# Thirty unread transposes of the identity among TensorE's first waits, in a chain of cross-attention layers

## The chip, the cores and the metric

The kernel runs on one core of one Trainium2 chip. The metric is the device time of one execution in microseconds (us), as the median of several runs; lower is better.

## The reference

Eight sequences `x` of 128 tokens by 256 features pass through four layers that attend to a context `ctx` of the same shape. L0 is attention of `x` on `ctx` and an MLP. L1 has `x` as queries, and as keys and values `ctx` and `x` together. L2 attends twice with 16 heads of width 128 and has an MLP with exact GELU. L3 is self-attention, cross-attention and an MLP. L0, cut to what matters here:

```python
x = layer_norm(hidden_states, ln1_w, ln1_b)
q = (x @ q_w + q_b).reshape(B, LQ, H, HD).transpose(0, 2, 1, 3)
k = (encoder_hidden_states @ k_w + k_b).reshape(B, LK, H, HD).transpose(0, 2, 1, 3)
v = (encoder_hidden_states @ v_w + v_b).reshape(B, LK, H, HD).transpose(0, 2, 1, 3)
attn = softmax(where(mask, q @ k.T * scale, mask_value))
hidden = (attn @ v).reshape(B, LQ, D) @ cproj_w + cproj_b + residual
```

## The kernel before

Everything stays in SBUF between the layers; all arithmetic is float32, some of it split into high and low parts. The work is cut into four streams of two sequences (`NS` = 4, `SB` = 2). Each of the five engines has its own program, written out by hand, and they wait for one another by named semaphores (`s["..."]`). For L0 and L1 (stage A) and for the MLP of L2 with L3 (stage C) the order is a hand-written list of steps, `ORDER_ONE` and `ORDER_TWO` (L395 and L434), which every engine walks through, each doing its own part of a step; the heads of L2 (stage B) lie between them in a loop over turns (L781).

The change touches the beginning of TensorE's program. Its steps there, by name, with the stream they serve:

- `cols` (L768 to L774): after `ident_made` and `cols_loaded`, two transposes turn the 218 rows of biases and scales, `raw`, into columns; VectorE copies them out and prepares them (L1087 to L1104).
- `ctx 0 5` (`features`, L503 to L511, named L510 in the trace): four transposes of the context of stream 0; ScalarE copies them to `ctxT_all`.
- `k L0 0 0 1` (`keys`, L547, through `by_features`, L518): after `w_k0_loaded`, the keys of stream 0. It is four matmuls of float32 operands in the program; each shows as two records in the trace. ScalarE copies them four times, biased and masked by parity, to `A kT` (L1186).
- `turn_in L0 in 0 3` and `ctx 1 2` (L510): transposes of the normalised `A xn` of stream 0, which GpSimd makes (L1427), and of the context of stream 1; ScalarE makes `A hT` and `ctxT_all` of them.
- `q L0 0 4` (`queries`, L541) and `k L0 1 0 7`, both by L518: queries of stream 0, which VectorE copies to `A qT` (L842), and keys of stream 1.
- `scores 0` (L613): the first scores, which need `q_drained` and `k_drained`; VectorE applies the mask (L931), takes the minima (L938), and ScalarE the exponentials (L1266). VectorE sums them (L943), and GpSimd divides (L1473).

VectorE's own order has the statistics of all four streams of `x` (L870, L873, L880) ahead of the copy of the first queries. The transposes write the banks 1, 5, 3 and 2 of PSUM; banks 6 and 7 are first used later. SyncE issues the loads one behind the other (L1681 to L1717): `cols`, context and `x` of stream 0, the weights of keys, values and queries of L0, and then the rest.

Of the kernel before, what the change touches and what calls it, by code (L numbers as in the profile page):

```python
# [12 lines left out]
P = 128  # L13
# [72 lines left out]

LO_ON_POOL = {(2, 0), (2, 2)}
KEY_BIASES = {"L0": ("L0_k_b", 0), "L1": ("L1_k_b", 0), "L3s": ("L3_b_qkv", 2), "L3c": ("L3_b_kv", 0)}


class Signal:
# [102 lines left out]
class Memory:  # L194
    def __init__(self, nc, ctx):
        def sb(name, shape, dtype=F32, where=ctx):
            return where.enter_context(nc.sbuf_tensor(name, shape, dtype))

        self.psum = ctx.enter_context(nc.psum_tensor("psum", [P, 8, BANK], F32))
        self.ident, self.of_head = sb("ident", [P, P]), sb("of_head", [P, HC])  # L200
        self.parity, self.bk_parity = sb("parity", [P, 2]), sb("bk_parity", [P, len(KEY_BIASES), C, 2])
        self.cols = sb("cols", [P, NCOL])
# [113 lines left out]
    def bank(self, k):  # L316
        return self.psum[:, k, :]
# [20 lines left out]
class Layer:  # L338


    def __init__(self, m, name):
# [17 lines left out]
        else:  # L359
            kv, b = w["L3_w_kv"], col["L3_b_kv"]  # L360
            self.wq, self.wk, self.wv, self.wo = w["L3_w_q"], kv[:, :, 0:D], kv[:, :, D:2 * D], w["L3_w_co"]
            self.bq, self.bv, self.row = col["L3_b_q"], b[:, 2:4], "L3_b_co"
        self.bk = m.bk_parity[:, list(KEY_BIASES).index(name), :, :]
        self.slots = [self.part.slots[n] for n in SLOTS[name]]
# [108 lines left out]
def layers_of(m, *names):  # L473
    return {name: Layer(m, name) for name in names}


def units_one(m):
    l0, l1 = Layer(m, "L0"), Layer(m, "L1")
    return [u for ly in (l0, l1) for k in range(NS) for u in ly.steps[k]]
# [8 lines left out]
def tensor_program(nc, m, s, d):  # L488
    pe, bank = nc.tensor, m.bank
    held = {}  # L490

    def claim(k, signal, event):

        if k in held:
            last, what = held[k]
            pe.wait_ge(s[last].sem, s[last].at(what))
        held[k] = (signal, event)

    def wait_features(event):
        on = "features_act" if d.engine[event] == "ACT" else "features_dve"  # L500
        pe.wait_ge(s[on].sem, s[on].at(event))

    def features(event, src, k, e):  # L503
# [6 lines left out]
                i = pe.transpose(bank(k)[:, (c * SB + b) * P:(c * SB + b + 1) * P], src[:, b, c * P:(c + 1) * P], m.ident[:, :])  # L510
        i.then_inc(s["turned"].sem, s["turned"].mark(event))  # L511

    def by_features(event, signal, drain, wt, src, o, k):
        claim(d.take(event, k), drain, event)
        k = d.bank[event]
        for n in range(2):
            for c in range(C):
                i = pe.matmul(bank(k)[:, n * T:(n + 1) * T], wt[:, c, (o + n) * P:(o + n + 1) * P], src[:, c, :], start=c == 0, stop=c == C - 1)  # L518
        i.then_inc(s[signal].sem, s[signal].mark(event))
# [3 lines left out]
    def once(signal, value):  # L523

        if signal not in loaded:
            loaded.add(signal)
            pe.wait_ge(s[signal].sem, value)

    def stage(st, part, layers, units):
# [9 lines left out]
                features(event, part.xn[k], z, "parts" if of == "mlp" else "ACT")  # L539

        def queries(name, k, z):  # L541
            wait_features((name, "in", k))
            if st == "A":
                once("w_q0_loaded" if name == "L0" else "w_one_loaded", 16)
            by_features((name, "q", k), "q_projected", "q_drained", layers[name].wq, part.hT[k], 0, z)

        def keys(name, k, src, z):  # L547
            if st == "C":
                once("w_c_loaded", 16 * (NP_ - 2))
            if st == "A":  # L550
                once("w_k0_loaded" if name == "L0" else "w_one_loaded", 16)
            if name == "L0":
                wait_features(("ctx", k))
            elif name == "L3s" or src == 1:
                wait_features((name, "in", k))
            by_features((name, "k", k, src), "k_projected", "k_drained", layers[name].wk, layers[name].sources(m, k)[src], 0, z)
# [96 lines left out]
        def do(what, *a):  # L653
# [3 lines left out]
            elif what == "turn_in":  # L657
                turn_in(*a)
            elif what == "q":
                queries(*a)  # L660
            elif what == "k":
                keys(*a)
            elif what == "v":
                values(*a)
            elif what == "up":
                up(*a)
            elif what == "down":
                down(*a)
            elif what == "scores":
                scores(*a)  # L670
            elif what == "turn":
                turn(*a)
            elif what == "weigh":
                weigh(*a)
            elif what == "project":
                project(*a)
            elif what == "keys_of":
                project_heads(1, "k", a[0])
            elif what == "values_of":
                values_ahead(1, a[0])  # L680
            elif what == "queries_of":
                project_heads(1, "q", 0, a)
            elif what == "output":
                output(2, NP_ - 1, a[0], a[0])
# [81 lines left out]


    pe.wait_ge(s["ident_made"].sem, s["ident_made"].at("ident"))  # L768
    pe.wait_ge(s["cols_loaded"].sem, 32)
    for k in range(2):  # L770
        n = min(P, NCOL - k * P)
        i = pe.transpose(bank(1)[:, k * P:k * P + n], m.col_rows[0:n, k, :], m.ident[0:n, 0:n])
    i.then_inc(s["cols_turned"].sem, s["cols_turned"].mark("cols"))
    held[1] = ("cols_made", "cols")  # L774

    one = stage("A", m.A, layers_of(m, "L0", "L1"), units_one(m))
    two = stage("C", m.Cs, layers_of(m, "L3s", "L3c"), units_two(m))
# [56 lines left out]
def vector_program(nc, m, s, d):  # L834
# [262 lines left out]
    def parities():  # L1097
# [3 lines left out]
        dve.wait_ge(s["parity_made"].sem, s["parity_made"].at("parity"))  # L1101
        for n, (name, first) in enumerate(KEY_BIASES.values()):
            for z in range(2):
# [668 lines left out]
def build(nc, known):  # L1772
    ins = {n: nc.dram_tensor(f"in_{n}", shape, INPUT_TYPES.get(n, F32), kind="ExternalInput").ap() for n, shape in INPUTS.items()}
    out = nc.dram_tensor("out_0", (B, S, D), F32, kind="ExternalOutput").ap()
    with ExitStack() as ctx:
        m, s, d = Memory(nc, ctx), Signals(nc, ctx, known), Drains()
        tensor_program(nc, m, s, d)
        vector_program(nc, m, s, d)
        scalar_program(nc, m, s, d)
        gpsimd_program(nc, m, s, d)  # L1780
        sync_program(nc, m, s, d, ins, out)
        return s.table()
# [30 lines left out]
```

## Time and profile before

| | |
|---|---|
| median of 3 runs | 1071.72 us (1071.56, 1071.72, 1073.53) |
| the profiled execution, its own time | 1073.25 us |
| its span, first to last instruction | 1072.0 us, mean granted TensorE clock 0.997 |
| TensorE (PE) busy | 1030.7 us, 96% |
| VectorE, ScalarE, GpSimd busy | 720.2, 596.1, 602.4 us |
| TensorE's part of the chain that ended last | 71% |

The profiled execution is 1.53 us above the median of the runs; times inside it are counted from its first instruction. PE is TensorE's matmul (transposes are matmuls by the identity too), PEld its loading of weights, DVE VectorE, ACT ScalarE, POOL GpSimd, SP the engine that issues the loads here. A granted clock of 1.00 is 2.4 GHz, and 0.50 is 1.2 GHz. Since each engine works through a fixed order, a wait ends when the last of its conditions is met, and the question at the beginning is which engine's condition that is.

### The profile page before, as it was taken

The page shows a single profiled execution, that of the slowest core. Times are in us where ns is not written, and L with a number is a line of the kernel's source. Part 1 is how long each engine was busy: PE and PEld are TensorE (multiplying, and loading weights), DVE is VectorE, ACT ScalarE, POOL GpSimd, SP SyncE. Part 2 cuts the span into 40 slices and gives each one's busy share as a digit, 9 for nine tenths or more (in the row PEclk, how much of TensorE's full clock was granted, in tenths as well). Part 3 has the DMA queues.
Part 4 walks back from the last instruction along what each step waited for, and adds up shares of the span by engine and source line. Part 5 has one row for each costly group of instructions (what it writes and reads, how often), then busy time and mean ns, then how long its engine had stood idle before and what let it go on. Part 6 is the DMA issues. An engine that isn't in the chain of part 4 may idle for free.

```text
span 1072.0 us, 20784 instructions
## 1 busy us (share of the span) xinstructions
PE 1030.7 (96%) x8050; PEld 914.2 (85%) x8050; DVE 720.2 (67%) x1084; ACT 596.1 (56%) x1311; POOL 602.4 (56%) x629
## 2 busy tenths in 40 slices
PE   6899999999999999999999999999998999989998
PEld 5678888788888999999988999999997888767877
DVE  5898787889446655655567655765654378898661
ACT  4988787778533332222334233333225489999972
POOL 5774557564753443433376433553525588899771
PEclk9999999999999999999999999999999999999999
DMA  9200000100112222112130111111100000000000
GB/s 333 98 2 1 2 2 2 40 1 2 50 60 79 79 69 70 50 50 80 40 102 1 51 30 40 40 31 30 31 1 2 1 1 3 2 1 1 1 21 20
DMA packets 33785, 40.70 MB, mean 38 GB/s; under 512 B 2111, under 2 KB 31257, under 8 KB 32025
## 3 DMA queue, kind: packets, MB, share of 16 engines
q1 hardware_dynamic: 33689, 39.38, 11.4%
q8 instruction: 65, 1.06, 0.4%
q14 instruction: 31, 0.25, 0.1%
HBM read 38.32 MB, written 1.05 MB: 37 GB/s over the span
## 4 chain that ended last, share of the span: by engine, by line
PE 71%; POOL 10%; ACT 7%; DVE 6%; issue 5%; DMA 0%; SPq 0%; POOLq 0%; DVEq 0%; ACTq 0%
PE psum L703 13%; PE psum L597 8%; PE psum L585 7%; PE psum L763 7%; PE psum L717 7%; PE psum L751 5%; PE psum L731 4%; PE psum L623 4%; PE psum L518 4%; ACT C tile L1266 3%; PE psum L613 3%; PE psum L638 2%; POOL C tile L1467 2%; PE psum L740 2%; PE psum L570 2%
## 5 line engine op out<-in xcount | busy, mean ns | idle before, releaser
L1560 POOL TENSOR_TENSOR B tile<-B tile,B rec 128x1024 f32<-128x1024 f32 x32 | 60.7, 1897 | 204.8 <-DVE B rec L1054 204.8
L1473 POOL TENSOR_TENSOR A tile<-A tile,outer rec 128x1024 f32<-128x1024 f32 x48 | 90.9, 1902 | 79.3 <-DVE outer rec L945 79.2
L1328 ACT ACTIVATE B own<-B max 128x8 f32<-128x8 f32 x32 | 6.7, 209 | 163.9 <-DVE B tile L1041 163.9
L1266 ACT ACTIVATE A tile<-A tile,outer min 128x128 f32<-128x128 f32 (+1 forms) x256 | 92.3, 448 | 2.4 <-DVE outer min L938 2.4
L1186 ACT ACTIVATE B kT<-psum,B bcol 128x1024 f32<-128x1024 f32 x32 | 35.7, 1116 | 98.4 <-PE psum L703 98.4
L1082 DVE TENSOR_TENSOR x_all<-x_all,psum 128x512 f32<-128x512 f32 x64 | 42.6, 684 | 55.1 <-PE psum L763 55.1
L1266 ACT ACTIVATE C tile<-C tile,outer min 128x128 f32<-128x128 f32 x256 | 77.4, 399 | 1.1 <-DVE outer min L938 0.9
L717 PE MATMUL psum<-B v hi,B cT hi 128*128 128x256 f32 x256 | 74.0, 289 | 0.3 <-ACT B kT L1186 0.3
L717 PE MATMUL psum<-B v hi,B cT lo 128*128 128x256 f32 x256 | 72.4, 283 | 0.0
L717 PE MATMUL psum<-B v lo,B cT hi 128*128 128x256 f32 x256 | 72.4, 283 | 0.0
L842 DVE TENSOR_SCALAR B qT<-psum,B bcol 128x1024 f32<-128x1024 f32 x32 | 41.1, 1283 | 44.7 <-PE psum L703 44.7
L1473 POOL TENSOR_TENSOR C tile<-C tile,outer rec 128x1024 f32<-128x1024 f32 x32 | 60.3, 1898 | 11.4 <-DVE outer rec L945 11.2
L751 PEld LDWEIGHTS psum<-B PT,B v 128*128 128x128 f32 x512 | 61.4, 191 | 3.5 <-ACT B PT L1337 1.6
L931 DVE TENSOR_TENSOR A tile<-m,psum 128x1024 f32<-128x1024 f32 x48 | 56.3, 1214 | 12.0 <-PE psum L613 11.9
L751 PE MATMUL psum<-B PT,B v 128*128 128x128 f32 x512 | 62.2, 275 | 1.1 <-ACT B PT L1337 1.1
L1235 ACT COPY A PT<-psum 128x512 f32<-128x512 f32 x96 | 51.5, 593 | 20.9 <-PE psum L623 20.9
L731 PE MATMUL psum<-B kT,B qT 128*128 128x128 f32 x512 | 62.2, 275 | 0.0
L943 DVE TENSOR_REDUCE outer sum<-A tile 128x4 f32<-128x1024 f32 (+1 forms) x48 | 58.0, 1209 | 4.1 <-ACT A tile L1266 4.0
L731 PEld LDWEIGHTS psum<-B kT,B qT 128*128 128x128 f32 x512 | 59.9, 192 | 0.2
L1070 DVE SCALAR_TENSOR_TENSOR B OT1 lo<-psum,B bvcol,B OT1 hi 128x512 fp32r<-128x512 f32 x32 | 24.0, 751 | 51.7 <-ACT B OT1 hi L1186 50.5
L597 PE MATMUL psum<-weights,A aT 128*128 128x256 f32 x256 | 57.7, 380 | 0.3 <-issue 0.3
L597 PE MATMUL psum<-weights,C aT 128*128 128x256 f32 x256 | 57.1, 380 | 0.7 <-ACT C aT L1226 0.7
(237 smaller groups left out, 3362.1 us busy)
## 6 DMA issues: line engine op xcount, KB each, us to landing
weights<-in_weights_c SPq DMA_DIRECT2D x6, 1024.0 KB, 6.8
raw<-in_wq SPq DMA_DIRECT2D x32, 128.0 KB, 2.6
raw<-in_wk SPq DMA_DIRECT2D x32, 128.0 KB, 2.7
raw<-in_wv SPq DMA_DIRECT2D x16, 256.0 KB, 2.8
raw<-in_wo SPq DMA_DIRECT2D x16, 256.0 KB, 2.9
weights<-in_weights_a SPq DMA_DIRECT2D x1, 3072.0 KB, 21.0
weights<-in_weights_a SPq DMA_DIRECT2D x1, 2048.0 KB, 11.5
wide<-in_bias_v SPq DMA_DIRECT2D x2, 1024.0 KB, 9.1
```

The source lines that it names most:

```text
L585: i = pe.matmul(bank(z)[:, n * T:(n + 1) * T], w[wp][:, c, n * P:(n + 1) * P], h[hp][:, c, :], start=(c, wp, hp) == (0, 0, 0), stop=c == C ...
L597: i = pe.matmul(bank(z)[:, 0:D], part.aT(k)[:, c, b * P:(b + 1) * P], w2[:, c, :], start=c == 0, stop=c == FC - 1)
L703: i = pe.matmul(bank(banks[n]), wt[wp][:, c, :], src[sp][:, c, n * BANK:(n + 1) * BANK], start=(c, wp, sp) == (0, 0, 0), stop=c == C - 1 a ...
L717: i = pe.matmul(bank(z)[:, k * 2 * HK:(k + 1) * 2 * HK], m.bcT[cp][:, c, (2 * n + k) * S:(2 * n + k + 1) * S], m.cut["v"][wp][:, c, :], st ...
L731: i = pe.matmul(bank(2 * h + b // 4)[:, (b % 4) * S:(b % 4 + 1) * S], m.qT[h][:, b * S:(b + 1) * S], m.kT[h][:, b * S:(b + 1) * S], start= ...
L751: i = pe.matmul(bank(z)[:, k * P:(k + 1) * P], m.vv[:, 4 * n + k, h * HK:(h + 1) * HK], m.bPT[:, h, n, k * P:(k + 1) * P], start=True, sto ...
L763: i = pe.matmul(bank(z)[:, k * D:(k + 1) * D], m.bOT[h][op][:, (2 * n + k) * S:(2 * n + k + 1) * S], m.cut["o"][wp][:, h, :], start=(h, op ...
L931: dve.tensor_tensor(tile(u, ly.nk), mask.to_broadcast(shape), sc, ALU.subtract).then_inc(s["masked"].sem, s["masked"].mark((st, u)))
L943: dve.tensor_reduce(part.sum[:, u % 4, 0:ly.per], tile(u, ly.nk), AX.X, ALU.add).then_inc(s["sum_made"].sem, s["sum_made"].mark((st, u)))
L1266: i = act.activation(of_head, of_head, ACT.Exp, bias=part.min[:, u % 4, h:h + 1], scale=-1.0)
L1473: pool.tensor_tensor(tile(u, ly.nk), tile(u, ly.nk), part.rec[:, u % 4, 0:ly.per].unsqueeze(2).to_broadcast([P, ly.per, ly.nk]), ALU.mult) ...
L1560: pool.tensor_tensor(tv, tv, m.brec[:, h, :].unsqueeze(2).to_broadcast([P, B, S]), ALU.mult).then_inc(s["normalised"].sem, s["normalised"] ...
```

## The change

A table `WARM` names four places in TensorE's program, and a function `warm(event)` issues the number of transposes that stands there. Each has the identity as both operands and writes the same 128 columns of bank 6, signals nothing and is read by nobody. There are 8 between the wait for the identity and the wait for `cols`, 4 behind the two transposes of `cols`, 10 at the head of the first `keys`, and 8 at the head of the first `queries`, 30 in all. Nothing else is added, moved or removed on any engine.

```diff
+WARM = {"cols": 8, "ctx": 4, ("L0", "k", 0, 0): 10, ("L0", "q", 0): 8}
...
+    def warm(event):
+
+        for _ in range(WARM.get(event, 0)):
+            pe.transpose(bank(6)[:, 0:P], m.ident[:, :], m.ident[:, :])
+
...
         def queries(name, k, z):
+            warm((name, "q", k))
             wait_features((name, "in", k))
...
         def keys(name, k, src, z):
+            warm((name, "k", k, src))
             if st == "C":
...
     pe.wait_ge(s["ident_made"].sem, s["ident_made"].at("ident"))
+    warm("cols")
     pe.wait_ge(s["cols_loaded"].sem, 32)
...
     held[1] = ("cols_made", "cols")
+    warm("ctx")
```

TensorE's first instructions before, with what each waits for (`wide` is the raw context, `raw` the rows of `cols`):

```order
L772 MATMUL psum<-ident,raw 128x128 [waits barrier_Pool_Activation_PE_DVE_SP_release,cols_loaded,ident_made]
L772 MATMUL psum<-ident,raw 128x90
L510 MATMUL psum<-ident,wide 128x128 [waits ctx_loaded0]
L510 MATMUL psum<-ident,wide 128x128 x3
L518 MATMUL psum<-ctxT_all,weights 128x256 [waits cols_made,features_act,w_k0_loaded]
L518 MATMUL psum<-ctxT_all,weights 128x256 x3
L510 MATMUL psum<-ident,A xn 128x128 [waits xn_pool]
```

The same stretch with the change (L514 is the former L510, L527 the former L518, L784 the former L772):

```order
L520 MATMUL psum<-ident 128x128 [waits barrier_Pool_Activation_PE_DVE_SP_release,ident_made]
L520 MATMUL psum<-ident 128x128 x7
L784 MATMUL psum<-ident,raw 128x128 [waits cols_loaded]
L784 MATMUL psum<-ident,raw 128x90
L520 MATMUL psum<-ident 128x128 x4
L514 MATMUL psum<-ident,wide 128x128 [waits ctx_loaded0]
L514 MATMUL psum<-ident,wide 128x128 x3
L520 MATMUL psum<-ident 128x128 x10
L527 MATMUL psum<-ctxT_all,weights 128x256 [waits cols_made,features_act,w_k0_loaded]
L527 MATMUL psum<-ctxT_all,weights 128x256 x3
L514 MATMUL psum<-ident,A xn 128x128 [waits xn_pool]
```

The added ones stand ahead of the waits in TensorE's queue, and so each group is issued as soon as the work before it is; only the first group waits for the identity. The last eight stand in the same way ahead of the wait of the first queries.

## Rows read from the trace of the kernel before

**Rows 1.** The page, busy time and granted clock, then the chain's shares by engine
```profile
PE 1030.7 (96%) x8050; PEld 914.2 (85%) x8050; DVE 720.2 (67%) x1084; ACT 596.1 (56%) x1311; POOL 602.4 (56%) x629
...
PEclk9999999999999999999999999999999999999999
...
PE 71%; POOL 10%; ACT 7%; DVE 6%; issue 5%; DMA 0%; SPq 0%; POOLq 0%; DVEq 0%; ACTq 0%
```
**Rows 2.** The chain that ended last, from 2.7 us: start, length, what
```profile
2.70 4.50 DMA weights<-in_weights_a
...
7.24 3.78 PE psum L518 x8
11.03 1.01 PE psum L510 x8
...
14.02 5.41 PE psum L518 x16
19.43 1.12 PE psum L613 x16
...
20.64 2.35 DVE A tile L931 x2
```
**Rows 3.** Stretches of TensorE: stretch, length, busy (records), granted clock, DMA
```profile
7.20:11.10 3.90, 3.86 (x10) 1.00 0.97 248
...
12.10:14.00 1.90, 0.00 (x0) 1.00 1.08 381
...
14.60:17.90 3.30, 3.30 (x9) 0.50 1.03 434
```
**Rows 4.** L518 by source in 7.2:10.8, 14.8:17.5, 18.1:19.3: ns min/median/max, first and last start
```profile
L518 PE MATMUL psum<-ctxT_all,weights x8: 634/634/795, 7.2 to 10.4; 128*128 128x256 f32 x8
...
L518 PE MATMUL psum<-A hT,weights x6: 627/634/634, 14.6 to 16.7; 128*128 128x256 f32 x6
...
L518 PE MATMUL psum<-ctxT_all,weights x7: 379/379/597, 17.5 to 19.1; 128*128 128x256 f32 x7
```
**Rows 5.** L510 by source in 4.6:5.8, then a row of the chain from 800 us
```profile
L510 PE MATMUL psum<-ident,wide x4: 421/421/473, 4.7 to 5.4; 128*128 128x128 f32 x4
...
871.92 3.52 PE psum L518 x16
```
**Rows 6.** Timeline of VectorE from 15.9 us: start, busy, what, idle before and its releaser
```profile
15.90 0.17 DVE L880 TENSOR_SCALAR outer ve<-outer mv 128x2 f32<-128x2 f32 x1
17.36 0.88 DVE L842 TENSOR_SCALAR A qT<-psum,cols 128x256 f32<-128x256 f32 x2 [1.29 <-PE psum L518]
```
**Rows 7.** Timeline of all engines, 0 to 12 us
```profile
1.30 0.29 POOL L1578 TENSOR_SCALAR_AFFINE_SELECT ident<-ident 128x128 f32<-128x128 f32 x1 [0.24 <-POOL of_head L1576]
...
3.13 0.60 PE L772 MATMUL psum<-ident,raw 128*128 128x128 f32 x2 [3.13 <-DMA raw<-in_cols]
...
4.66 1.11 PE L510 MATMUL psum<-ident,wide 128*128 128x128 f32 x4 [0.93 <-DMA wide<-in_ctx]
...
6.70 1.14 DVE L1104 TENSOR_SCALAR bk_parity<-cols,parity 128x2 f32<-128x2 f32 x8
...
7.60 2.47 POOL L1427 TENSOR_SCALAR A xn<-x_all,outer mv,outer rstd 128x256 f32<-128x256 f32 x2
...
11.42 0.60 PE L510 MATMUL psum<-ident,wide 128*128 128x128 f32 x4
```
**Rows 8.** The chain from 800 us: the up-projection of L2's MLP, and later pieces of it
```profile
822.57 7.48 PE psum L585 x48
...
850.63 3.03 PE psum L585 x24
```
**Rows 9.** Stretch 823.6:826.9 of TensorE, then 1031.8:1035.1, and L623 in it by source
```profile
823.60:826.90 3.30, 3.30 (x18) 0.50 0.02 5
...
1031.80:1035.10 3.30, 1.96 (x18) 1.00 0.12 39
...
L623 PE MATMUL psum<-ident,C tile x16: 272/273/300, 1031.9 to 1035.1; 128*128 128x128 f32 x16
```

## The prediction

> **What bounds the kernel now.** I began with the page. TensorE is busy for 96% of the span and holds 71% of the chain that ended last, at a granted clock that reads nine tenths or more in every slice [rows 1]. A change to TensorE's first 14 us can therefore only matter by when the later, saturated work begins.
>
> The chain of waits for the beginning came next [rows 2]. It runs from the load of the key weights, landed at 7.20, through 8 records of key matmuls (3.78 us), transposes, ScalarE's copies of them (over by 14.02), 16 records of matmuls for the queries and the next keys (5.41 us), and the scores, to VectorE's first masking at 20.64. Up to that point TensorE stands in the chain for 3.78 + 1.01 + 5.41 + 1.12 = 11.3 us.
>
> Then I asked at what clock those records ran. The stretch 14.60 to 17.90 has a granted clock of 0.50, 1.2 GHz, after TensorE had sat idle from 12.1 to 14.0; the stretch 7.20 to 11.10 shows 1.00 [rows 3]. The durations contradict that first 1.00. The same kind of matmul lasts 634 ns in the stretch at 0.50, 379 ns once the clock is back, and 634 ns again in 7.2 to 10.8 [rows 4]. So the first key matmuls ran at 1.2 GHz too, and I take its 1.00 there as a column without a record rather than a clock. The transposes tell the same: 421 ns at 4.7 us [rows 5] against 272 to 273 ns at full clock near the end [rows 9]. TensorE was at half clock up to about 11 us, when it had worked without a break since 7.24, then at full clock, and at half clock again from 14.6 to 17.9.
>
> **The change part by part: the price of the clock.** Elsewhere in the chain, at full clock, 16 records of this matmul take 3.52 us in the chain [rows 5], so 8 take 1.76.
>
> 1. Keys of stream 0: they start at 7.24, when their weights land, and end at 9.1 with their tail rather than at 11.03 (3.78 - 1.76 = 2.0).
> 2. From their end to the start of the queries the chain has 14.02 - 11.03 = 3.0 us, ScalarE's copies. GpSimd finishes `A xn` at 7.60 + 2.47 = 10.07 [rows 7]; four transposes at full clock take 0.60 [rows 7] and end at 10.7, before ScalarE is through the key copies (9.1 + 1.9 = 11.0). The queries start at 9.1 + 3.0 = 12.1, gained 1.9.
> 3. Queries and keys of stream 1 take 3.52 instead of 5.41 and end at 15.6 instead of 19.4, gained 3.8.
> 4. Here another engine is late next. VectorE's queue has the statistics of the last stream of `x` ahead of the copy of the queries, and they end at 15.90 + 0.17 = 16.07 however fast TensorE is. Today the copy starts at 17.36, released by TensorE, and takes 0.88 [rows 6]. With the change it ends at 16.95; the scores start at 17.0, and the masking 20.64 - 19.43 = 1.2 us later, with some 0.1 for the issue: 18.3. Gained: 20.64 - 18.3 = 2.3 us, not 3.8.
>
> **What the transposes cost.** Four of them start between 4.7 and 5.4 at half clock, 0.23 us apart [rows 5]; at full clock, 4 in 0.60 less a tail, about 0.11 apart [rows 7].
>
> - The first 8 start when the identity is made, 1.30 + 0.29 = 1.6, and hold TensorE until 1.6 + 8 x 0.23 = 3.4. The two transposes of `cols` move from 3.13 to 3.4. Their reader, VectorE's work up to L1104, ends at 6.70 + 1.14 = 7.84 [rows 7], and ScalarE needs it at 9.1. That cover is 1.2 us wide; the cost is nothing.
> - The 4 behind them run from 3.9 to 4.8 and hold the context's transposes 0.15 us beyond 4.66. Their copies have until 7.24: nothing.
> - The 10 begin at about 5.8. At full clock they end at 6.9, under the load that lands at 7.20: nothing. At half clock they take 2.3 and end at 8.1, and the keys start 0.8 late.
> - The 8 ahead of the queries begin at 11.0 and end at 11.9 at full clock, 0.2 us before the queries can start at 12.1: nothing, but this cover is thin.
>
> **Does the clock rise by then?** The added work makes TensorE busy from 1.6 to nearly 6.9, and again from 7.24 to 11.9, apart from short waits. Before, it rose after 3.9 us of unbroken matmuls. I take it as risen by 7.24 and kept through 14.6. The evidence on transposes is the stretch 1031.8 to 1035.1, where 16 transposes are nearly all that TensorE does and the granted clock stays at 1.00 [rows 9]. That shows that transposes keep it; that they raise it is my step, since in the trace of before nothing but matmuls did. The page of the Trainium skill that bears on this, "TensorE: Matmul & The Clock Gate" (Part 4: PE-mode transpose), says the opposite: work in transpose mode is not counted as activity, and the full clock doesn't engage for it. By that rule the gain would be absent and the 0.8 us above would be paid.
>
> **The sum.** The profiled execution: 1073.25 - 2.3 + 0 = 1070.95. From about 20 us on VectorE, then GpSimd, then TensorE carry the chain without a load in it, in a fixed order, so I let the whole 2.3 us arrive at the end; the lower bound is that none does.
>
> The median is not the profiled execution. That one has a second half-clock stretch from 823.6 to 826.9 [rows 9], in the up-projection of L2's MLP, on the chain. Its 48 records took 7.48 us, and 24 at full clock take 3.03 [rows 8]: 7.48 - 6.06 = 1.4 us. The other runs, at 1071.56 and 1071.72, lie 1.5 to 1.7 us lower, by about the price of one such stretch. If the median lacked the one at 823 us, the change takes its 2.3 us from it: 1071.72 - 2.3 = 1069.4. If it lacked the one at 14.6 us (5.41 - 3.52 = 1.9 us), 2.3 - 1.9 = 0.4 us is left: 1071.3. The trace can't say which. I take the middle, **1070.3 us**, 0.13% below the median. What a measurement of this kernel tells from no change is about 0.2%, or 2.1 us: under 1069.6 would be faster.
>
> **Rivals.**
>
> - *The transposes don't raise the clock (the page's rule).* For it: no rise before 7 us in the trace of before, although six transposes ran. Against it: rows 9. The keys start at 8.1 at half clock and raise it themselves; the rest follows 0.8 us later, as before: 1071.72 + 0.8 = 1072.5.
> - *The 2.3 us are absorbed.* After 20 us the engines wait for one another at many places, and one that is not on the chain now may take the place of the shifted one. Then 1071.7. Against it: no load and no unshifted engine in the chain after 20 us.
> - *Slower: the clock stays at half until the scores.* The unread transposes are then in the way everywhere. Keys at 8.1 to 11.9 (8 x 0.47), eight transposes of data to 13.7 and eight unread ones to 15.6 (8 x 0.23 each), queries and keys 2 x 3.78 = 7.6 to 23.2; against 19.4 that is 3.8 us late: 1075.5. It decides where the key matmuls too fail to raise the clock; before, the same 8 did. Beyond 2.1 us it would show as slower.
>
> **How the numbers follow.** Risen clock and arriving gain: 0.76, of which 0.32 below 1069.6 and 0.44 above. No rise: 0.12. Absorbed: 0.07. Slower: 0.05, to which I add 0.02 from the first rival, should new half-clock stretches come on top. That gives faster 0.32, same 0.61, slower 0.07. The range goes from 1069.0 (1069.4 with 0.4 us for the sizes) to 1072.3, short of the first rival's 1072.5, and leaves out about 2 in 10.
>
> **What would show it.** Key matmuls at 379 ns rather than 634 from 7.24 on; queries at 12.1 rather than 14.02; no stretch at 0.50 in the first 20 us; VectorE's copy of the queries released by its own statistics at 16.1; the first masking at 18.3. I am wrong if the key matmuls still last 634 ns, if they start at 8.1, or if the masking comes earlier than 20.64 but the last instruction does not.

## The result and the profile after

The changed kernel takes 1070.07 us (median of 20 runs, 1068.9 to 1071.06) against 1071.85 us of the kernel before (20 runs, 1070.68 to 1073.55): a ratio of 0.998, 95% interval 0.9973 to 0.9986. That is 1.8 us less, a gain clear of noise and just under the 0.2% that the prediction took as its bound. The profiled execution took 1069.27 us, with a span of 1068.0.

The timeline of TensorE in the changed kernel, at the beginning (L520 are the unread transposes; L784, L514, L527 and L624 are the former L772, L510, L518 and L613):

```profile
1.66 1.97 PE L520 MATMUL psum<-ident 128*128 128x128 f32 x8 [1.66 <-POOL ident L1591]
3.42 0.57 PE L784 MATMUL psum<-ident,raw 128*128 128x128 f32 x2
3.78 1.06 PE L520 MATMUL psum<-ident 128*128 128x128 f32 x4
4.63 1.06 PE L514 MATMUL psum<-ident,wide 128*128 128x128 f32 x4
5.49 1.89 PE L520 MATMUL psum<-ident 128*128 128x128 f32 x10
7.36 1.99 PE L527 MATMUL psum<-ctxT_all,weights 128*128 128x256 f32 x8
9.98 0.66 PE L514 MATMUL psum<-ident,A xn 128*128 128x128 f32 x4 [0.63 <-POOL A xn L1440]
...
10.91 1.04 PE L520 MATMUL psum<-ident 128*128 128x128 f32 x8
12.36 1.99 PE L527 MATMUL psum<-A hT,weights 128*128 128x256 f32 x8 [0.41 <-ACT A hT L1199]
14.19 1.89 PE L527 MATMUL psum<-ctxT_all,weights 128*128 128x256 f32 x8
16.40 1.15 PE L624 MATMUL psum<-A kT,A qT 32*128 32x256 f32 x16 [0.32 <-DVE A qT L855]
```

The 8 records of the first keys take 1.99 us, 3.78 before [rows 2], and the 16 of queries and next keys end at 16.1, not 19.4. The queries wait for ScalarE and the scores for VectorE's copy of the queries; neither waits for TensorE's own work any more.

By source, the transposes of 1.6:6.4 and of 7.3:9, the first keys in the second stretch, and queries and keys in 12.3:16 (ns min/median/max, first and last start):

```profile
L520 PE MATMUL psum<-ident x17: 421/421/475, 1.7 to 6.3; 128*128 128x128 f32 x17
...
L520 PE MATMUL psum<-ident x1: 272/272/272, 7.1 to 7.1; 128*128 128x128 f32 x1
...
L527 PE MATMUL psum<-ctxT_all,weights x8: 379/379/483, 7.4 to 9.0; 128*128 128x256 f32 x8
...
L527 PE MATMUL psum<-A hT,weights x8: 379/379/483, 12.4 to 14.0; 128*128 128x256 f32 x8
```

The same unread transpose lasts 421 ns up to 6.3 us and 272 ns at 7.1 us. These are the durations of the half and of the full clock [rows 5, rows 9], so the clock rose between 6.3 and 7.1 us, and TensorE had done nothing but transposes until then. The keys then run at 379 ns rather than 634 [rows 4], and there is no stretch at 0.50 in the first 20 us.

VectorE's timeline in the same execution:

```profile
14.40 0.75 DVE L883 BATCH_NORM_STATS2 outer bn<-x_all 128x6 f32<-128x256 f32 x2 [0.29 <-DMA x_all<-in_x]
...
15.40 0.17 DVE L893 TENSOR_SCALAR outer ve<-outer mv 128x2 f32<-128x2 f32 x1
15.48 0.87 DVE L855 TENSOR_SCALAR A qT<-psum,cols 128x256 f32<-128x256 f32 x2
...
17.68 2.35 DVE L944 TENSOR_TENSOR A tile<-m,psum 128x1024 f32<-128x1024 f32 x2 [0.70 <-PE psum L624]
```

The copy of the queries follows the statistics without idle time, where it had waited 1.29 us for TensorE [rows 6]. The first masking is at 17.68 instead of 20.64 [rows 2]: 2.96 us earlier. Not all of it is the change's: the statistics of the last stream begin at 14.40, 14.89 in the execution of before, because that load of `x` landed half a microsecond earlier. The kernel before, repeated in experiment 1, has them at 13.98, so this varies without the change.

Whether that arrives is read from the chain 800 us later:

```profile
819.69 4.52 PE psum L596 x36
...
824.25 1.67 PE psum L596 x12
...
826.92 7.16 PE psum L608 x32
```

The up-projection starts at 819.69, 822.57 before [rows 8]: 2.88 us earlier, so almost nothing was absorbed in 800 us. Its 48 records take 6.2 us of the chain instead of 7.48, because this execution has no half-clock stretch there. 2.9 and 1.2 make 4.1 us; the spans, 1072.0 and 1068.0, differ by 4.0. The 2.9 arose at the beginning; the experiments tell what the 1.2 is, and why the median gained 1.8 and not 2.9.

### The profile page after: what moved, and what is told of

It is laid out like the page before. It is cut to its first block, busy times and chain, and to the rows that moved or that the text cites. A ratio compares the mean times of both kernels' runs of the same rounds, so it can differ in the third digit from the quotient of the medians.

```text
span 1068.0 us, 20843 instructions
## 1 busy us (share of the span) xinstructions
PE 1031.2 (97%) x8080; PEld 915.4 (86%) x8080; DVE 720.4 (67%) x1084; ACT 596.6 (56%) x1311; POOL 603.6 (57%) x629
## 4 chain that ended last, share of the span: by engine, by line
PE 70%; POOL 10%; ACT 7%; DVE 6%; issue 5%; DMA 1%; SPq 1%; POOLq 0%; DVEq 0%; ACTq 0%
PE psum L714 13%; PE psum L608 8%; PE psum L596 7%; PE psum L774 7%; PE psum L728 7%; PE psum L762 5%; PE psum L742 4%; PE psum L634 4%; PE psum L527 3%; ACT C tile L1279 3%; PE psum L624 3%; PE psum L649 2%; POOL C tile L1480 2%; PE psum L751 2%; PE psum L581 2%
## 5 line engine op out<-in xcount | busy, mean ns | idle before, releaser
L944 DVE TENSOR_TENSOR A tile<-m,psum 128x1024 f32<-128x1024 f32 x48 | 56.3, 1215 | 10.9 <-PE psum L624 10.8
```

The lines of the kernel that those rows point to most:

```text
L944: dve.tensor_tensor(tile(u, ly.nk), mask.to_broadcast(shape), sc, ALU.subtract).then_inc(s["masked"].sem, s["masked"].mark((st, u)))
```

## The experiments

All kernels ran in alternation with the kernel before, whose median was 1071.93 in the job of the first four, 1071.54 in that of the next four, and 1071.87 in the last.

**1. The kernel before, once more.** No edit; the granted clock of each run was to be compared with its time.

> The kernel before, once more, to see the granted clock of each of its runs. Theory (half-clock stretches at the beginning and at about 823 us make the differences between runs): the runs fall into groups by their mean granted clock; those with a mean clock of 0.998 or more lie near 1071.7 or below, those at 0.997 near 1073.3; the step between groups is 1.2 to 1.9 us. Rival (the differences have another cause, such as DMA): the times don't sort by the mean clock. Median 1071.9 by both.

Median 1071.8. The 32 runs of the kernel before in that job sort by their mean granted clock: 14 at 0.997 with a median of 1073.28 (1072.79 to 1073.75), 13 at 0.998 with 1071.63, 5 at 1.000 with 1070.19 (1070.01 to 1070.43). The changed kernel's 20 runs have two groups: 12 at 0.998 with 1070.49, 8 at 1.000 with 1069.28. No run of it has 0.997. The profiled execution of this repetition, at 1071.64, has one recorded stretch:

```profile
14.60:17.90 3.30, 3.30 (x9) 0.50 1.04 441
820.00:827.00 7.00, 5.40 (x42) 1.00 0.00 0
```

Half clock at 14.6, and none around 823, while the execution that the prediction was read from had both. The mean clock fits that count: one stretch of 3.3 us at 0.50 lowers the mean over 1072 us by 0.0015, so a mean of 0.998 is one recorded stretch, 0.997 two, and 1.000 none. The times sort as the theory had it, with steps of 1.65 and 1.4 us. But a mean doesn't tell where a stretch was: experiment 4, whose beginning is that of the kernel before, has 0.998 with the late stretch and without the early one. So the runs at 0.998, among which the median is, can be of either kind, in shares that no run shows.

**2. Without the 8 before the queries.**

```diff
-WARM = {"cols": 8, "ctx": 4, ("L0", "k", 0, 0): 10, ("L0", "q", 0): 8}
+WARM = {"cols": 8, "ctx": 4, ("L0", "k", 0, 0): 10}
```

> The changed kernel without the 8 transposes ahead of the first queries; 22 stay. Theory (the first 22 raise the clock, the 8 only keep it through the wait of about 1.3 us): key matmuls at 379 ns as in the changed kernel; the clock may fall in some runs for one stretch before the scores, which costs up to 1.9 us there, so 1070.1 to 1071.2 in the median. Rival (all 30 are needed, the wait before the queries always drops the clock): queries at 634 ns in the profile and a median of 1071.5 or more.

1070.69 us, ratio 0.9984 (0.9975 to 0.9993). Of 11 runs, 5 have a mean clock of 0.997, the level that the changed kernel never had. In the profiled execution the keys and queries ran at full clock:

```profile
7.12 1.99 PE L527 MATMUL psum<-ctxT_all,weights 128*128 128x256 f32 x8 [0.69 <-DMA weights<-in_weights_a]
...
12.11 1.99 PE L527 MATMUL psum<-A hT,weights 128*128 128x256 f32 x8 [1.03 <-ACT A hT L1199]
```

The 22 alone raise the clock, and in this execution it outlasted a wait of 1.03 us. The 8 remove a second loss that some runs have: with them none of the changed kernel's 20 runs has two stretches. That fits the theory's reading, though no profile shows where the second stretch of such a run was, and their own share, 0.6 us between medians of two jobs, is not resolved.

**3. Only the 8 before the queries.**

```diff
-WARM = {"cols": 8, "ctx": 4, ("L0", "k", 0, 0): 10, ("L0", "q", 0): 8}
+WARM = {("L0", "q", 0): 8}
```

> Only the 8 transposes ahead of the first queries; the 22 before them are gone. Theory (two stretches of half clock at the beginning, 2.0 us at the first keys and 1.9 us at the queries, of which VectorE's statistics cap the sum): key matmuls at 634 ns, the queries start at 14.0 as before, but at full clock; first masking at about 18.8; median 1071.0 to 1071.6, that is 0.3 to 0.9 us under the kernel before. Rival (the gain comes from the keys alone): the masking stays at 20.6 and the median at 1071.9.

1070.43 us, ratio 0.9986 (0.9977 to 0.9996): better than the 1071.0 to 1071.6 expected. The timeline of TensorE:

```profile
7.42 3.47 PE L527 MATMUL psum<-ctxT_all,weights 128*128 128x256 f32 x8 [1.58 <-DMA weights<-in_weights_a]
...
11.60 1.04 PE L520 MATMUL psum<-ident 128*128 128x128 f32 x8
13.89 1.99 PE L527 MATMUL psum<-A hT,weights 128*128 128x256 f32 x8 [1.25 <-ACT A hT L1199]
...
17.55 1.15 PE L624 MATMUL psum<-A kT,A qT 32*128 32x256 f32 x16
```

The keys are slow and the queries, at 13.89 nearly where they were, fast; the scores start at 17.55, 19.43 before, and the masking at 18.83, as the theory had it. This profile alone doesn't show that the 8 did it, because experiment 4 has fast queries without them. The mean clocks of the runs do: none of the 11 is at 0.997, 14 of 32 of the kernel before are, and seven are at 1.000, 5 of 32 before. By these counts the 8 remove the early stretch or make it rare. The two halves of the change give 1.2 and 1.5 us alone and 1.8 together; the intervals are 1.4 to 2 us wide, so whether they add isn't shown. The profiled run has a mean of 0.998, from a third place that can have half clock, at about 956 us.

**4. The same 30 where nothing waits.** They stand in TensorE's busiest stretch, ahead of an up-projection of L0, in a bank that this step overwrites.

```diff
-WARM = {"cols": 8, "ctx": 4, ("L0", "k", 0, 0): 10, ("L0", "q", 0): 8}
+WARM = {}
...
             d.take(event, z)
+            for _ in range(30 if event == ("L0", "up", 2, 0) else 0):
+                pe.transpose(bank(z)[:, 0:P], m.ident[:, :], m.ident[:, :])
```

> The same 30 transposes of the identity, but all of them ahead of the first up-projection of stream 2 in L0 (in a bank that this step has just claimed and overwrites), where TensorE is busy without a break and at full clock. Theory (transposes are worth only the clock that they raise in a wait): the beginning is as before, and 30 x 0.109 us = 3.3 us are added where nothing covers them: median 1074 to 1075.2. Rival (added instructions change the time by something else, such as code loading or the phase of the waits): a time near the kernel before or below it.

1074.94 us, ratio 1.0027 (1.0017 to 1.0036): 3.0 us slower. By source they are there in one piece:

```profile
L592 PE MATMUL psum<-ident x30: 272/272/273, 139.6 to 142.8; 128*128 128x128 f32 x30
```

3.2 us from the first start to the last, paid nearly in full. Extra instructions as such bring nothing, and what the transposes cost in the changed kernel is small only because of the waits that they fill.

The theory also said that the beginning is as before. In its profiled execution the keys are slow, 634 ns, as before. But the queries are fast, with no unread transpose near them and after a wait of 1.66 us, and the half-clock stretch is at 824 us (timeline, then two stretches):

```profile
13.98 1.99 PE L527 MATMUL psum<-A hT,weights 128*128 128x256 f32 x8 [1.66 <-ACT A hT L1201]
...
14.60:17.90 3.30, 3.30 (x19) 1.00 1.06 444
824.20:827.50 3.30, 3.30 (x15) 0.50 0.00 0
```

The first masking is at 18.91, against 20.64 and 20.29 in the two profiles that have the early stretch. The loss at the first keys is thus in all three profiles with the beginning of before, and the loss at the queries in two of them.

**5. Plain matmuls in place of the transposes.**

```diff
-WARM = {"cols": 8, "ctx": 4, ("L0", "k", 0, 0): 10, ("L0", "q", 0): 8}
+WARM = {"cols": 4, "ctx": 2, ("L0", "k", 0, 0): 5, ("L0", "q", 0): 4}
...
-            pe.transpose(bank(6)[:, 0:P], m.ident[:, :], m.ident[:, :])
+            pe.matmul(bank(6)[:, 0:P], m.ident[:, :], m.ident[:, :], start=True, stop=True)
```

> The changed kernel with plain float32 matmuls of the identity by the identity in place of the transposes, 15 of them (4, 2, 5 and 4), each of which should show as two records. Theory (any array work raises the clock, in transpose mode or not): as the changed kernel, median 1069.8 to 1070.5, key matmuls at 379 ns. Rival (transposes count less than matmuls): the clock rises earlier here than at the 6.8 us of the changed kernel, while fewer instructions are issued.

1069.38 us, ratio 0.9978 (0.9968 to 0.9989); the keys run as in the changed kernel:

```profile
5.39 1.28 PE L520 MATMUL psum<-ident 128*128 128x128 f32 x10
7.01 1.99 PE L527 MATMUL psum<-ctxT_all,weights 128*128 128x256 f32 x8 [0.34 <-DMA weights<-in_weights_a]
```

Each showed as two records, as expected. The interval overlaps that of the changed kernel, so no difference between the kinds of work is shown. The clock is up early here (10 records in 1.28 us), but in experiment 2 the same 10 transposes took 1.26 us, so the moment varies between executions and decides nothing about the kind of work.

**6. More transposes, ahead of the late stretch.** 10 before the first turned stream of L2's MLP, 6 before the second, 10 before its first up-projection.

```diff
-WARM = {"cols": 8, "ctx": 4, ("L0", "k", 0, 0): 10, ("L0", "q", 0): 8}
+WARM = {"cols": 8, "ctx": 4, ("L0", "k", 0, 0): 10, ("L0", "q", 0): 8, ("M2", "turn", 0): 10, ("M2", "turn", 2): 6, ("M2", "up", 0): 10}
...
             event = (name, of, k)
+            if of == "mlp":
+                warm((name, "turn", k))
...
             if o == 0:
+                warm((name, "up", k))
```

> The changed kernel with 26 more unread transposes: 10 ahead of the first turned stream of L2's MLP, 6 ahead of the second and 10 ahead of its first up-projection, the waits before the half-clock stretch that some runs have at about 823 us. Theory (that stretch is the difference between the two groups of runs of the changed kernel, 1069.3 and 1070.5): all runs in the lower group, median 1069.1 to 1069.5, mean clock 1.000 in all. Rival (the added ones stand on the path and cost what they save): 1070 or more, at clock 1.000.

1069.12 us, ratio 0.9973 (0.9962 to 0.9984). Five of 7 runs have a mean clock of 1.000, with a median of 1069.08. Two at 0.998 take 1069.94 and 1070.14, so "all runs" was too much. No profile shows where their stretch was. A run at 0.998 of the kernel of experiment 8, which has the same 26, had it at 955 us and none around 820. The timeline shows the waits filled:

```profile
813.34 1.25 PE L520 MATMUL psum<-ident 128*128 128x128 f32 x10
...
818.26 1.26 PE L520 MATMUL psum<-ident 128*128 128x128 f32 x10
819.62 0.39 PE L599 MATMUL psum<-C h hi,rows hi 128*128 128x256 f32 x1
```

The up-projection starts at 819.62, 819.69 in the changed kernel: the 26 are not in the way.

**7. VectorE's queue.** The statistics of stream 3 move behind the first queries.

```diff
-    ctx 0 5, stats L0 in 0, xn L0 in 0, stats L0 in 1, stats L0 in 2, xn L0 in 2, stats L0 in 3, k L0 0 0 1, turn_in L0 in 0 3, ctx 1 2, xn L0 in 1,
-    q L0 0 4, k L0 1 0 7, ...
+    ctx 0 5, stats L0 in 0, xn L0 in 0, stats L0 in 1, stats L0 in 2, xn L0 in 2, k L0 0 0 1, turn_in L0 in 0 3, ctx 1 2, xn L0 in 1,
+    q L0 0 4, stats L0 in 3, k L0 1 0 7, ...
```

> The changed kernel with the statistics of stream 3 moved behind the first queries in the list of steps, so that VectorE copies the queries without waiting for the last load of x. Theory (in the changed kernel VectorE's statistics end last ahead of the scores, not TensorE): the copy of the queries starts when they are made, at about 14.2; the scores then follow the keys of stream 1 at 15.9 instead of 16.4; the first masking at 17.7 moves only if the statistics now don't stand ahead of it; 0 to 0.5 us in the median. Rival (TensorE still ends last): no change in the start of the scores.

1069.29 us, ratio 0.9975 (0.9964 to 0.9985). VectorE's timeline:

```profile
14.24 0.88 DVE L855 TENSOR_SCALAR A qT<-psum,cols 128x256 f32<-128x256 f32 x2 [0.53 <-PE psum L527]
15.03 0.74 DVE L883 BATCH_NORM_STATS2 outer bn<-x_all 128x6 f32<-128x256 f32 x2
...
17.14 1.22 DVE L944 TENSOR_TENSOR A tile<-m,psum 128x1024 f32<-128x1024 f32 x1 [0.20 <-PE psum L624]
```

The copy now starts 1.24 us earlier, released by TensorE, the scores follow the keys at 15.86, and the masking is at 17.14 instead of 17.68. VectorE's queue was the cap, as step 4 of the prediction had it, and lifting it is worth 0.5 us at the masking in these two executions before the next condition ends last. The medians of the two kernels, with overlapping intervals, don't resolve it. The chain of this execution has the 10 unread transposes on it:

```profile
5.69 1.79 PE psum L520 x10
7.48 1.74 PE psum L527 x8
```

The keys waited for no load there, only for the 10 to end; this cover is used up.

**8. Both of the last two.** The edits of experiments 6 and 7 together.

> Both of the last two edits on top of the changed kernel. Theory: their gains add, since one is at the beginning and the other at 820 us: 1068.6 to 1069.4. Rival (the gain at the beginning is absorbed by GpSimd, whose order is changed too): as the kernel with 26 more transposes alone, 1069.1 to 1069.5, or above it.

1068.86 us, ratio 0.9969 (0.9958 to 0.9981), the lowest median of all. Four of 6 runs have a mean clock of 1.000 and a median of 1068.63. Its interval overlaps those of experiments 6 and 7, so that the gains add is likely, not shown. The profiled run, at 0.998, has full clock around 820 and half clock at another place:

```profile
955.00:956.00 1.00, 1.00 (x7) 0.50 0.00 0
```

**9. Half of each group.**

```diff
-WARM = {"cols": 8, "ctx": 4, ("L0", "k", 0, 0): 10, ("L0", "q", 0): 8}
+WARM = {"cols": 4, "ctx": 2, ("L0", "k", 0, 0): 5, ("L0", "q", 0): 4}
```

> The changed kernel with half of each group (4, 2, 5 and 4 transposes, 15 in all, about 1.6 to 3.2 us of work instead of 3.3 to 6.4). Theory (the clock rises only when TensorE has been at work nearly without a break, and each group covers a wait): the 15 fill half of each wait, so the clock rises late or falls again in many runs, and the median lies between the kernel before and the changed one, 1070.6 to 1071.4. Rival (any few transposes do): as the changed kernel, 1070.1.

1070.39 us, ratio 0.9983 (0.9974 to 0.9992), a little better than expected; against the changed kernel the two medians don't tell. The profile does:

```profile
1.65 1.11 PE L520 MATMUL psum<-ident 128*128 128x128 f32 x4 [1.65 <-POOL ident L1591]
...
5.63 1.27 PE L520 MATMUL psum<-ident 128*128 128x128 f32 x5
7.89 3.78 PE L527 MATMUL psum<-ctxT_all,weights 128*128 128x256 f32 x8 [0.99 <-DMA weights<-in_weights_a]
...
14.67 1.99 PE L527 MATMUL psum<-A hT,weights 128*128 128x256 f32 x8 [0.61 <-ACT A hT L1199]
```

With 11 unread transposes ahead of them, and idle time between the groups, the keys of this execution still ran at half clock. The queries ran at full clock, which they also did in experiment 4 without any.

**10. Without the 10 before the keys,** on top of experiment 8.

```diff
-WARM = {"cols": 8, "ctx": 4, ("L0", "k", 0, 0): 10, ("L0", "q", 0): 8, ("M2", "turn", 0): 10, ("M2", "turn", 2): 6, ("M2", "up", 0): 10}
+WARM = {"cols": 8, "ctx": 4, ("L0", "q", 0): 8, ("M2", "turn", 0): 10, ("M2", "turn", 2): 6, ("M2", "up", 0): 10}
```

> The kernel with 26 more transposes and the later statistics of stream 3, without the 10 transposes ahead of the first keys. Theory (the 10 serve to keep the clock through the wait for the first weights, and cost only where they are issued at half clock into that wait's end): without them some runs start the keys at half clock; VectorE's cap is gone in this version, so each such run is up to 2.0 us longer; median 1069.0 to 1070.0 against 1068.9 with them. Rival (the 10 are in the way of the keys more than they help): 1068.3 to 1068.8.

1069.76 us, ratio 0.9975 (0.9966 to 0.9984), inside the range of the theory. In the profiled execution TensorE worked from 1.66 to 5.70, then waited:

```profile
6.89 3.78 PE L527 MATMUL psum<-ctxT_all,weights 128*128 128x256 f32 x8 [1.19 <-DMA weights<-in_weights_a]
```

The keys are slow again, even though they could start 0.5 us earlier than in the changed kernel, and the masking is at 18.60 where experiment 8 has 17.84. In the profiles, then, the 10 in that wait help more than they hinder; the intervals of the two medians overlap. The times don't sort by the mean clock here: the 4 runs at 0.998 have a median of 1068.83, the 7 at 1.000 one of 1069.82. Why is open.

**The twelve profiles together.** The last column is the span less the start of the first masking, that is, all that comes after the beginning.

| kernel | key records, ns | half clock recorded from | first masking | rest |
|---|---|---|---|---|
| before | 634 | 14.6 and 823.6 | 20.64 | 1051.4 |
| 1, before again | 634 | 14.6 | 20.29 | 1050.1 |
| changed | 379 | none | 17.68 | 1050.3 |
| 2, without the 8 | 379 | 820.7 | 18.12 | 1051.3 |
| 3, only the 8 | 634 | about 956 | 18.83 | 1050.5 |
| 4, late 30 | 634 | 824 | 18.91 | 1054.8, or 1051.6 without its 3.2 |
| 5, matmuls | 379 | 954 | 17.58 | 1050.5 |
| 6, 26 more | 379 | none | 17.78 | 1050.0 |
| 7, statistics later | 379 | 819.3 | 17.14 | 1051.3 |
| 8, both | 379 | 954 | 17.84 | 1050.5 |
| 9, half | 634 | none | 19.61 | 1050.2 |
| 10, without the 10 | 634 | none | 18.60 | 1050.2 |

The keys ran at full clock in all six profiles with 22 unread records ahead of them (22 transposes, or 11 matmuls of two records each), and at half clock in all six with fewer. The rest is 1050.0 to 1050.3 without a late stretch, wherever the masking was: what is gained there arrives at the end. A stretch at 820 us adds 1.1 us, and one at 955 us 0.2 to 0.5 us; without it, in the changed kernel, GpSimd and VectorE hold the chain there.

## Why the prediction was right, and where it was not

- **What the clock was at the beginning: right.** The granted clock read 1.00 up to 14.6 us, and the durations said half. The changed kernel shows the drop from 421 to 272 ns within one row of identical transposes.
- **Do transposes raise the clock: right, against the page.** The prediction called this its own step. "TensorE: Matmul & The Clock Gate" of the Trainium skill (Part 4: PE-mode transpose) has the full clock not engage for such work, which "doesn't count as PE-busy the same way". The prediction's rival by that rule came to 1072.5 us. Here it rose after transposes alone, between 6.3 and 7.1 us, and the kernel took 1070.07. The measurement decides. The row that the prediction leaned on, 16 transposes in 3.3 us at 1.00 [rows 9], was weak evidence, as experiment 4 kept the clock through 1.66 us without any work.
- **Keys and queries (steps 1 to 3): right but for 0.3 us.** Queries were forecast at 12.1 and started at 12.36. The tail of the keys was mis-sized: the last record starts at 9.0 and lasts 0.38, so they ended at 9.4 rather than 9.1.
- **The cap by VectorE (step 4): right in kind, mis-sized.** The masking was forecast at 18.3 and came at 17.68. The last load of `x` let the statistics begin at 14.40, where the prediction, with its end at 16.07 "however fast TensorE is", had taken over 14.89, so the gain in front was 2.96 us, not 2.3. In experiment 2 those statistics began at 14.83 and the masking came at 18.12, a gain of 2.5. In the nine profiles where they stand ahead of the queries, these statistics start between 13.98 and 15.01. The load of `x` is thus a condition of its own behind VectorE's queue, and its size varies by a microsecond.
- **The cost of the transposes: right but for the 10.** The other groups ended at 3.4, 4.6 and 11.9. The 10 were forecast to end at 6.9, at full clock. In this execution the clock rose only while they ran, and they ended at 7.36. The keys started then, 0.12 us later than before, and experiment 7 has the 10 on the chain.
- **Arrival at the end: right.** 2.96 us at the masking are 2.88 at 820 us, and in the table above the time behind the masking doesn't depend on when it came. The rival of absorption is out.
- **The median: the middle hit, in part by luck.** The prediction asked which stretch the median run of before lacked, and took the middle of 1069.4 and 1071.3 because it couldn't tell. It asked for one answer, and the runs show a mixture. Where an execution had the early stretch, the masking moves from 20.3 or 20.6 to between 17.6 and 18.1, by 2.2 to 3.1 us. Where it had not, it moves from 18.9, by 0.8 to 1.3 us. The median's 1.8 us lies between. That the mixture comes out near the middle was not worked out.
- **Two terms in it were mis-sized.** For a run without the early stretch the prediction left 2.3 - 1.9 = 0.4 us of gain. Experiment 4, with its statistics at 14.86, has the masking at 18.91, and experiment 2, at 14.83, has it at 18.12: 0.8 us. The late stretch was priced at 1.4 us from the chain, and costs 1.1 us in the table. The changed kernel keeps it in some runs: 8 of 20 are at 1.000, with 1069.28, and of the 12 at 0.998 ten lie between 1070.33 and 1071.06, as a stretch at 820 us would have it, and two at 1069.03 and 1069.49, as one at 955 us would.
- **The slower rival** needed the clock to stay at half until the scores; in none of the twelve profiles did it.

## What to carry to other kernels

Compare the duration of one kind of matmul in the first microseconds with its duration later, whatever the clock column says. If TensorE begins at half clock and its first real work is on the chain, unread transposes in the waits before it are free as long as they end before the wait does. How many are needed has to be tried: here half as many were too few in the execution that was profiled. Such a gain is capped by the next engine or load that ends last, and a program with waits in its middle can have the same loss there. Half clock after a wait came in some executions of one kernel and not in others, so one profile can't tell which losses the median run has. Count the mean clocks of many runs beside it, and don't credit an edit with a fast stretch before a profile without the edit has been seen slow more than once.

## What the runs showed of the hardware beyond that

The kernel before and the changed one have runs in groups 1.2 to 1.7 us apart in their medians, sorted by mean granted clock (0.997, 0.998, 1.000), which in the twelve profiles goes with two, one or no recorded half-clock stretch. Half clock after a wait was seen at three places, 14.6, 820 and 955 us, at none of them in every execution. The mean is blind to the time before its first record: in experiments 3, 9 and 10 the profiled keys ran at half clock while the column read 1.00, and the runs of 9 and 10 have a mean of 1.000 all the same.
